# Weighting and adding expert results as two steps, and a bank-by-bank wait behind the row blocks

## The chip, the cores and the metric
The kernel runs on one core of a Trainium2 chip. The core has five engines that run in parallel, each in its own program order, and synchronise by semaphores: TensorE (PE, matrix products into the eight PSUM banks; its weight loads are shown as PEld), VectorE (DVE), ScalarE (ACT), GpSimd (POOL) and SyncE (SP, which issues DMA transfers; POOL issues indirect ones). The metric is the device time of one execution in microseconds. All tensors are float32.

## The reference
1,024 tokens (4 batches of 256) of 128 features pass through two gated layers:

```
x = x + tanh(g_xattn) * xattn(layernorm(x), ctx)      # local attention-free transformer block
x = x + tanh(g_ffn)   * moe(layernorm(x))             # mixture of 8 experts, top 2

moe(x): scores = x @ gate_w.T                         # 8 scores per token
        top 2 of 8, softmax over the two -> probs (0 for the other six)
        hidden_e = silu(x @ w1_e) * (x @ w2_e)        # 128 -> 256 features
        out_e    = hidden_e @ w3_e                    # 256 -> 128 features
        y        = sum over e of probs_e * out_e
```

The change touches only the mixture of experts, the second half of the work.

## The kernel before
All engines walk one list of steps (`STEPS`, L139). Each step has a place number in the tables of L67 to L117 (`STEP_AT`, `IN_AT`, `HID_AT`, `SUM_AT` and so on), the list is sorted by it, and each engine executes of each step the instructions that are its own. So the tables set the order of the work on every engine, and nothing overtakes within an engine.

The 1,024 tokens are handled in two halves.

The first half (512 tokens, "dense") goes through all eight experts. An expert is two units (u = 0 to 15) of 128 hidden features. "Unit in" (L1177) makes two products of 512 columns on PE, each of three matmuls (high and low parts of the operands, L974), one into an H1 bank (0 or 1), one into an H2 bank (2 or 3). "Hidden" takes the silu of the H1 bank on ACT (L912) and multiplies it by the H2 bank on DVE (L709). "Unit out" (L1195) multiplies hidden by w3 on PE (L1205) and sums an expert's two units in a Y bank (6 or 7). "Expert sum" (L712) is DVE's: it multiplies the expert's probabilities `pall` by the Y bank (L718) and adds the product to `acc` (L725). The probabilities come back from DRAM, spread over all partitions. The last unit is cut in two parts of 256 columns. Units 0 to 10 run ahead of the blocks described next, units 11 to 15 behind them (`SPLIT = 11`).

The second half (512 tokens) is routed: each token's two rows are scattered by POOL's indirect DMAs into blocks of 128 rows that share an expert (L444), SP loads them back in eight chunks of two blocks (L386), and fifteen blocks are computed. For a chunk PE transposes the rows (L1127), ACT copies the high part (L808), DVE makes the low part (L687). For a block: "block in" is three matmuls (L1143 to L1145) into bank 0 or 1; "block hidden" a silu on ACT (L890) and a product on DVE (L693); "block transposed" two transpositions on PE into bank 3 (L1154), copied out by ACT; "block out" the product with w3 into bank 2 (L1167), evicted by ACT into `ys` (L903). "Back" then is an indirect DMA of POOL that scatters the rows to `y_dram` (L450). When all fifteen have landed, SP reads the rows back into `yg` (L404) and DVE adds them to its tokens in "rows summed" (L700, L702). The results leave by three stores of SP (L406, L409, L411).

Ahead of the blocks POOL also computes the low parts of the expert weights (L425); those of experts 5, 6 and 7 follow POOL's scatters. Unit 10 needs that of expert 5, the first block all eight.

Unit 11 is the first unit behind the blocks and shares banks with them: bank 1 was a block's input bank, bank 3 the transposition's; unit 12 shares banks 0 and 2 with them. Before the change every unit from 11 on waits for all that the blocks do in any of these banks (L1183 to L1186). On PE the order at the two places that the change touches is

```
... unit out 7, unit out 8, unit in 10, chunk 0, unit out 9, chunk 1, block in 0, block in 1 ...
... block transposed 14, block out 13, unit out 10, block out 14, unit in 11, unit in 12, unit in 13, unit out 11, ...
```

and on DVE

```
... hidden 7, expert sum 0, 1, 2, hidden 8, expert sum 3, hidden 9, hidden 10, chunk 0, chunk 1, block hidden 0, 1, chunk 2 ...
... expert sum 5, hidden 14, rows summed, hidden 15, expert sum 6, expert sum 7
```

Of the kernel before, what the change touches and what calls it, by code (L numbers as in the profile page):

```python
# [49 lines left out]
ECH = EH // P  # L50
# [6 lines left out]
DENSE = TPB  # L57
SPLIT = 11
NB = (2 * HT * P + E * (P - 1)) // P
# [5 lines left out]


STEP_AT = {  # L67
    "x stats": (0, 1, 8, 20),
    "emb transposed": (2, 3, 26, 27),
    "emb": (5, 6, 21, 23),  # L70
    "keys and values": (7, 9, 29, 31),
    "key maximum": (11, 15, 37, 38),
    "query": (13, 18, 46, 47),
    "ek and ekv transposed": (14, 32, 48, 49),
    "emb + bo": (16, 35, 36, 54),
    "ekv": (19, 25, 44, 45),
    "aft": (22, 41, 62, 65),
    "xf again": (30, 132, 133, 134),
    "attention": (33, 57, 76, 83),
    "y": (34, 52, 70, 74),  # L80
    "z1 stats": (43, 59, 81, 85),
    "x + beta": (50, 51, 53, 75),
    "n1": (58, 64, 82, 87),
    "a": (63, 67, 86, 91),
    "feed forward 0": (68, 73, 92, 94),
    "a + b2": (69, 71, 90, 105),
    "feed forward 1": (77, 78, 95, 96),
    "feed forward 2": (84, 88, 103, 109),
    "z2 stats": (93, 98, 108, 114),
    "z2 times gamma": (97, 100, 110, 118),  # L90
    "x1": (99, 101, 113, 120),
    "xf": (102, 104, 116, 122),
    "xf transposed": (106, 107, 125, 129),
    "xf low": (111, 112, 142, 203),
    "scores": (119, 136),
    "top 2": (126, 135),
    "route": (127, 138),
    "probs transposed": (148,),
}

WEIGHTS_AT = {"band": 4, "exp": 10, "ew": 12, "gate low": 60, "order": 61, "rank": 153, "owners": 177}

HI_AT = [17, 24, 39, 40, 42, 55, 66, 89]
LO_AT = [28, 56, 72, 79, 80, 149, 172, 173]
IN_AT = [117, 123, 124, 147, 150, 159, 160, 161, 164, 165, 180, 276, 277, 278, 284, 287]
HID_AT = [115, 121, 130, 151, 154, 155, 157, 162, 170, 181, 182, 273, 274, 275, 280, 282]
OUT_AT = [128, 131, 156, 158, 166, 174, 175, 178, 179, 184, 270, 283, 288, 289, 290, 291]
SUM_AT = [163, 167, 168, 176, 271, 279, 285, 286]
SPREAD_AT = [137, 139, 140, 141, 143, 144, 145, 146]
LOAD_AT = [152, 169, 171, 210, 211, 213, 229, 236]  # L110
BACK_AT = [196, 197, 199, 209, 220, 221, 222, 226, 245, 263, 264, 265, 266, 292, 293]
CHUNK_AT = [183, 185, 190, 208, 224, 231, 240, 252]
BLOCK_IN_AT = [186, 187, 192, 200, 204, 214, 218, 227, 232, 238, 242, 247, 253, 257, 260]
BLOCK_HID_AT = [188, 189, 193, 198, 205, 212, 217, 225, 233, 237, 243, 248, 251, 256, 261]
BLOCK_T_AT = [191, 194, 201, 207, 215, 219, 230, 234, 239, 244, 249, 254, 258, 262, 268]
BLOCK_OUT_AT = [195, 202, 206, 216, 223, 228, 235, 241, 246, 250, 255, 259, 267, 269, 272]
ROWS_AT = [281]  # L117
HID_SLOTS = 4
BLOCK_SLOTS = 3
XG_SLOTS = 2 * CHUNK  # L120
# [5 lines left out]
def steps():  # L126

    timed = [(at, name, i) for name, ats in STEP_AT.items() for i, at in enumerate(ats)]
    timed += [(at, name, None) for name, at in WEIGHTS_AT.items()]
    for name, ats in (("weights high", HI_AT), ("weights low", LO_AT), ("unit in", IN_AT), ("hidden", HID_AT),  # L130
                      ("unit out", OUT_AT), ("expert sum", SUM_AT), ("spread", SPREAD_AT), ("load", LOAD_AT), ("chunk", CHUNK_AT),
                      ("block in", BLOCK_IN_AT), ("block hidden", BLOCK_HID_AT), ("block transposed", BLOCK_T_AT),
                      ("block out", BLOCK_OUT_AT),
                      ("back", BACK_AT), ("rows summed", ROWS_AT)):
        timed += [(at, name, i) for i, at in enumerate(ats)]
    return [(name, i) for _, name, i in sorted(timed, key=lambda t: t[0])]


STEPS = steps()  # L139


# [3 lines left out]
BLOCK_BANK, BLOCK_T_BANK, BLOCK_Y_BANK, CHUNK_BANK, RANK_BANK = [0, 1], 3, 2, 4, 5  # L145
# [21 lines left out]
def build(nc, x_in, ctx_in, ident_in, cols_in, rows_in, pos_in, wa_in, w1_in, w2_in, gate_in, experts_in, grid_in, blank_in, out):  # L167
    with ExitStack() as stack:
# [8 lines left out]
        x = sb("x", [P, TILES, D])  # L177
# [5 lines left out]
        gate = sb("gate", [P, E])  # L183
# [22 lines left out]
        emb = sb("emb", [P, TILES, D])  # L206
# [3 lines left out]
        y = sb("y", [P, B, T])  # L210
        n1 = sb("n1", [P, B, TPB, D])
# [3 lines left out]
        xf = sb("xf", [P, DENSE, TPB, D])  # L215
# [7 lines left out]
        top = sb("top", [P, HT, 8])  # L223
# [5 lines left out]
        weighed = sb("weighed", [P, 2, HT, E])  # L229
        probs = sb("probs", [P, HT, E])  # L230
        pT = sb("pT", [E, HALF])
        pall = sb("pall", [P, E, HALF])
# [58 lines left out]
        bhid_done, bhidT_done, first_done, rows_done = sem("bhid_done"), sem("bhidT_done"), sem("first_done"), sem("rows_done")  # L291
        hid_done, yp_done, acc_done = sem("hid_done"), sem("yp_done"), sem("acc_done")
# [19 lines left out]
        def parts(u):  # L312

            return (slice(0, T), slice(T, HALF)) if u == UNITS - 1 else (slice(0, HALF),)

        def y_bank(v, part):

            return bank[H1_BANK[(UNITS - ECH) % 2] if part else Y_BANK[v % 2]]
# [181 lines left out]
        def _(dve):  # L500
# [203 lines left out]
            def hidden(u):  # L704

                dve.wait_ge(h2_ready, u + 1)
                for i, cut in enumerate(parts(u)):
                    dve.wait_ge(silu_done, u + i + 1)
                    dve.tensor_tensor(hid[:, u % HID_SLOTS, cut], hid[:, u % HID_SLOTS, cut],  # L709
                                      bank[H2_BANK[u % 2]][:, cut], ALU.mult).then_inc(hid_done, 1)  # L710

            def add_expert(v):  # L712

                e = v
                dve.wait_ge(p_back[e // 2], 32)
                for i, cut in enumerate(parts(ECH * v + ECH - 1)):
                    dve.wait_ge(y_ready, ECH * (v + 1) + i)
                    dve.tensor_tensor(pall[:, e, cut], pall[:, e, cut], y_bank(v, i)[:, cut],  # L718
                                      ALU.mult).then_inc(yp_done, 1)
                    if e == 0:  # L720
                        dve.wait_ge(x1T_done, DENSE)
                    dve.wait_ge(yp_done, v + 1 + i)
                    if v:
                        dve.wait_ge(acc_done, v)
                    dve.tensor_tensor(acc[:, cut], acc[:, cut], pall[:, e, cut], ALU.add).then_inc(acc_done, 1)  # L725

            for step, i in STEPS:
# [51 lines left out]
                    add_rows()  # L779
                if step == "hidden":  # L780
                    hidden(i)
                if step == "expert sum":
                    add_expert(i)
                if step == "exp":

                    for r in range(TPB):
                        dve.wait_ge(band_done, TPB + r + 1)
                        dve.tensor_reduce(wmax[:, r:r + 1], pos[:, r, :], AX.X, ALU.max).then_inc(band_step, 1)
                    dve.wait_ge(band_step, TPB)
                    dve.tensor_scalar(wneg[:, :], wmax[:, :], -1.0, None, ALU.mult).then_inc(band_step, 1)  # L790
                    dve.wait_ge(ld_cols, 16)
                    dve.tensor_scalar(negbq[:, :], cols[:, C_BQ:C_BQ + 1], -1.0, None, ALU.mult).then_inc(consts_done, 1)
                    dve.wait_ge(gates_done, 2)
                    dve.tensor_scalar(halftf[:, :], tf[:, :], 0.5, None, ALU.mult).then_inc(consts_done, 1)
                    dve.tensor_scalar(neghalftf[:, :], tf[:, :], -0.5, None, ALU.mult).then_inc(consts_done, 1)
# [177 lines left out]
        def _(pe):  # L973
# [197 lines left out]
            def probsT():  # L1171
# [2 lines left out]
                    mm = pe.transpose(bank[PT_BANK][0:E, P * t:P * t + P], probs[:, t, :], ident[:, :])  # L1174
                mm.then_inc(pT_ready, 1)

            def expert_in(u):  # L1177

                e, c = divmod(u, ECH)
                pe.wait_ge(wlo_done, e + 1)  # L1180
                pe.wait_ge(xfTlo_done, DENSE)
                pe.wait_ge(x1T_done, DENSE)
                if u >= SPLIT:  # L1183
                    pe.wait_ge(bhid_done, NB)
                    pe.wait_ge(bhidT_done, NB)
                    pe.wait_ge(ys_done, NB)  # L1186
                for part, (banks, freed, ready) in enumerate(((H1_BANK, silu_done, h1_ready),
                                                              (H2_BANK, hid_done, h2_ready))):
                    if u >= 2:
                        pe.wait_ge(freed, u - 1)  # L1190
                    cut = slice(EH * part + P * c, EH * part + P * c + P)
                    product(bank[banks[u % 2]][:, :], ex_hi[:, e, cut], ex_lo[:, e, cut],
                            xfT_hi[:, :], xfT_lo[:, :]).then_inc(ready, 1)
# [131 lines left out]
```

## Time and profile before

| | us |
|---|---|
| median of three runs | 121.35 (121.08 to 121.58) |
| the profiled execution | 121.36 |
| its span, first to last instruction | 119.6 |
| PE busy | 106.6 (89%) |
| DVE busy | 82.6 (69%) |
| ACT busy | 64.4 (54%) |
| POOL busy | 49.7 (42%) |

The span is the stretch that the trace shows; 1.76 us of the execution lie around it. Busy shares are means over the whole span, so they tell which engine has most to do, not which wait counts at a given place. That is read from the chain of waits (the work that ended last, followed back from the end) and from the timeline. Times in the rows below are microseconds from the start of the span.

### The profile page before, as it was taken

How to read it: one execution, taken by the hardware profiler on the slowest of the kernel's cores; microseconds unless marked ns; L12 is line 12 of the kernel's file. 1: busy time of each engine (PE TensorE's matmuls, PEld its weight loads, DVE VectorE, ACT ScalarE, POOL GpSimd, SP SyncE). 2: the span in 40 equal slices, each digit the busy share in tenths (PEclk: the TensorE clock that was granted, in tenths of full speed). 3: DMA queues.
4: the chain of work that ended last, by engine and by line, in shares of the span. 5: the costliest groups of instructions: out<-in, count | busy, mean ns of one | idle time of the engine just before them, and what ended most of it. 6: DMA issues, size and time to landing. Idle time of an engine off the chain costs nothing.

```text
span 119.6 us, 2016 instructions
## 1 busy us (share of the span) xinstructions
PE 106.6 (89%) x580; PEld 83.5 (70%) x580; DVE 82.6 (69%) x272; ACT 64.4 (54%) x158; POOL 49.7 (42%) x64
## 2 busy tenths in 40 slices
PE   5675979799999999999999997689999999799970
PEld 5562759698999689986758841357888887587650
DVE  0879998969955957998986769965245434226982
ACT  0246756888877789458614230327688777342300
POOL 1446240959542332420007778700666666720000
PEclk9999999999999999999999999999999999999999
DMA  3889999000000000000009981670011111114022
GB/s 103 257 243 326 360 421 456 0 0 8 0 0 0 0 5 0 0 0 3 0 28 224 259 335 47 157 177 0 22 49 44 44 44 47 49 44 142 33 88 90
DMA packets 7595, 12.28 MB, mean 103 GB/s; under 512 B 1432, under 2 KB 4888, under 8 KB 7568
## 3 DMA queue, kind: packets, MB, share of 16 engines
q1 hardware_dynamic: 5984, 10.14, 25.8%
q0 software_dynamic: 736, 1.52, 3.7%
q10 hardware_dynamic: 864, 0.49, 1.5%
q8 instruction: 5, 0.08, 0.3%
q14 instruction: 6, 0.05, 0.1%
HBM read 10.09 MB, written 3.05 MB: 110 GB/s over the span
## 4 chain that ended last, share of the span: by engine, by line
PE 63%; DMA 8%; issue 7%; ACT 6%; POOL 5%; DVE 4%; SPq 3%; POOLq 1%; DVEq 0%
PE bank L1051 6%; PE bank L1065 6%; PE bank L1167 6%; DMA ex<-experts_in 5%; PE bank L1205 5%; PE bank L976 5%; PE bank L978 4%; PE bank L977 4%; POOL xg_dram L444 4%; DMA cx<-ctx_in 3%; PE bank L1143 3%; PE bank L1154 3%; PE bank L1145 3%; PE bank L1144 3%; PE bank L1019 3%
## 5 line engine op out<-in xcount | busy, mean ns | idle before, releaser
L419 POOL TENSOR_TENSOR rstd<-ve,mhalf 128x2 f32<-128x2 f32 x16 | 11.3, 703 | 25.5 <-DVE ve L513 25.4
L912 ACT ACTIVATE hid<-bank 128x512 f32<-128x512 f32 (+1 forms) x17 | 9.6, 572 | 19.5 <-PE bank L978 15.5
L1205 PE MATMUL bank<-hid,ex 128*128 128x512 f32 (+1 forms) x36 | 15.5, 552 | 1.6 <-DVE hid L709 1.6
L709 DVE TENSOR_TENSOR hid<-hid,bank 128x512 f32<-128x512 f32 (+1 forms) x17 | 10.9, 652 | 7.0 <-PE bank L978 6.6
L976 PE MATMUL bank<-xfT_hi,ex_hi 128*128 128x512 f32 x32 | 13.8, 432 | 1.0 <-ACT ys L903 0.7
L693 DVE TENSOR_TENSOR bhid<-bhid,bank 128x256 f32<-128x256 f32 x15 | 6.3, 422 | 10.1 <-ACT bhid L890 9.2
L444 POOL DMA_INDIRECT xg_dram<-xfs,pos_id x8 | 8.1, 1009 | 11.7 <-DVE pos_id L670 9.6
L978 PE MATMUL bank<-xfT_hi,ex_lo 128*128 128x512 f32 x32 | 12.6, 394 | 0.0
L977 PE MATMUL bank<-xfT_lo,ex_hi 128*128 128x512 f32 x32 | 12.6, 393 | 0.0
L450 POOL DMA_INDIRECT y_dram<-kv,hr x8 | 7.7, 961 | 11.0 <-ACT kv L903 11.0
L425 POOL TENSOR_TENSOR ex_lo<-ex,ex_hi 128x512 fp32r<-128x512 f32 x8 | 10.1, 1283 | 1.9 <-ACT ex_hi L808 1.9
L1205 PEld LDWEIGHTS bank<-hid,ex 128*128 128x128 f32 x36 | 6.3, 190 | 5.9 <-issue 4.2
L1167 PE MATMUL bank<-ex,bhidT 128*128 x60 | 9.6, 283 | 0.0
L725 DVE TENSOR_TENSOR acc<-acc,pall 128x512 f32<-128x512 f32 (+1 forms) x9 | 8.9, 992 | 0.4
L1167 PEld LDWEIGHTS bank<-ex,bhidT 128*128 128x128 f32 x60 | 7.8, 190 | 1.5 <-issue 1.4
L976 PEld LDWEIGHTS bank<-xfT_hi,ex_hi 128*128 128x128 f32 x32 | 6.0, 188 | 3.5 <-issue 1.3
L1065 PE MATMUL bank<-w,hr 128*128 128x128 f32 x64 | 8.5, 275 | 0.0
L890 ACT ACTIVATE bhid<-bank 128x256 f32<-128x256 f32 x15 | 5.8, 384 | 4.8 <-PE bank L1145 4.8
L1019 PE MATMUL bank<-ewT,kv 128*128 128x256 f32 x32 | 7.7, 383 | 0.3 <-issue 0.3
L450 POOL DMA_INDIRECT y_dram<-ys,hr x7 | 6.7, 957 | 3.0 <-ACT ys L903 3.0
L1051 PE MATMUL bank<-aT,w 128*128 128x256 f32 x32 | 7.8, 388 | 0.0
L1065 PEld LDWEIGHTS bank<-w,hr 128*128 128x128 f32 x64 | 7.8, 192 | 0.0
(146 smaller groups left out, 250.5 us busy)
## 6 DMA issues: line engine op xcount, KB each, us to landing
ex<-experts_in SPq DMA_DIRECT2D x4, 768.0 KB, 8.5
pall<-p_dram SPq DMA_DIRECT2D x8, 256.0 KB, 5.7
xg_dram<-blank_in SPq DMA_DIRECT2D x1, 975.0 KB, 12.2
hr<-xg_dram SPq DMA_DIRECT2D x7, 130.0 KB, 2.6
x<-x_in SPq DMA_DIRECT2D x4, 128.0 KB, 2.9
cx<-ctx_in SPq DMA_DIRECT2D x4, 128.0 KB, 3.5
w<-w_in SPq DMA_DIRECT2D x2, 256.0 KB, 3.5
yg<-y_dram SPq DMA_DIRECT2D x1, 512.0 KB, 3.1
```

Source lines behind the costliest of these rows:

```text
L419: pool.tensor_tensor(rstd[:, norm, tok(b)], ve[:, norm, tok(b)], mhalf[:, :], ALU.pow).then_inc(rstd_done[norm], 1)
L444: pool.indirect_dma_start(xg_dram[:, :], bass.IndirectOffsetOnAxis(pos_id[:, k, t:t + 1], 0), xfs[:, t, k, :], None).then_inc(spread_out, 16)
L450: pool.indirect_dma_start(y_dram[:, :], bass.IndirectOffsetOnAxis(gathered_row(j)[:, D + 1:D + 2].bitcast(U32), 0), expert_rows(j), None). ...
L709: dve.tensor_tensor(hid[:, u % HID_SLOTS, cut], hid[:, u % HID_SLOTS, cut], bank[H2_BANK[u % 2]][:, cut], ALU.mult).then_inc(hid_done, 1)
L976: pe.matmul(dst, w_hi, m_hi, start=first, stop=False)
L977: pe.matmul(dst, w_hi, m_lo, start=False, stop=False)
L978: return pe.matmul(dst, w_lo, m_hi, start=False, stop=last)
L1019: mm = pe.matmul(bank[MAIN[b]][:, T * k:T * k + T], kv[:, b, i, k, :], ewT[:, i, :], start=(i == 0), stop=(i == TPB - 1))
L1051: mm = pe.matmul(bank[[AUX, MAIN][s][b]][:, T * c:T * c + T], w1[:, cut], aT[:, b, :], start=True, stop=True)
L1065: mm = pe.matmul(bank[AUX[b]][:, cut], hr[:, b, c, cut], w2[:, c, :], start=False, stop=(c == HCH - 1))
L1167: mm = pe.matmul(bank[BLOCK_Y_BANK][:, 0:D], bhidT[:, u % BLOCK_SLOTS, c, :], weights_of(ex, u, cut), start=(c == 0), stop=(c == ECH - 1))
L1205: mm = pe.matmul(y_bank(v, i)[:, tokens], ex[:, v, cut], hid[:, u % HID_SLOTS, tokens], start=(c == 0), stop=(c == ECH - 1))
```

## The change
`add_expert` is cut in two steps. "Expert weighed" multiplies the probabilities by the Y bank, "expert sum" adds the product to `acc`; each has its own table of places, so that the two can be put apart. "exp" is cut in the same way, its last instructions on DVE being a step "constants" directly behind it. In PE's `expert_in` the wait for everything that the blocks do is replaced by `blocks_left`, which waits bank by bank, for units 11 and 12 alone.

```
-            def add_expert(v):
-                e = v
+            def weigh_expert(e):
                 dve.wait_ge(p_back[e // 2], 32)
-                for i, cut in enumerate(parts(ECH * v + ECH - 1)):
-                    dve.wait_ge(y_ready, ECH * (v + 1) + i)
-                    dve.tensor_tensor(pall[:, e, cut], pall[:, e, cut], y_bank(v, i)[:, cut], ALU.mult).then_inc(yp_done, 1)
-                    if e == 0:
-                        dve.wait_ge(x1T_done, DENSE)
-                    dve.wait_ge(yp_done, v + 1 + i)
-                    if v:
-                        dve.wait_ge(acc_done, v)
+                for i, cut in enumerate(parts(ECH * e + ECH - 1)):
+                    dve.wait_ge(y_ready, ECH * (e + 1) + i)
+                    dve.tensor_tensor(pall[:, e, cut], pall[:, e, cut], y_bank(e, i)[:, cut], ALU.mult).then_inc(yp_done, 1)
+
+            def add_expert(e):
+                if e == 0:
+                    dve.wait_ge(x1T_done, DENSE)
+                else:
+                    dve.wait_ge(acc_done, e)
+                for i, cut in enumerate(parts(ECH * e + ECH - 1)):
+                    dve.wait_ge(yp_done, e + 1 + i)
                     dve.tensor_tensor(acc[:, cut], acc[:, cut], pall[:, e, cut], ALU.add).then_inc(acc_done, 1)
...
+            def blocks_left(b):
+                if b in BLOCK_BANK:
+                    pe.wait_ge(bhid_done, NB - (NB - 1 - BLOCK_BANK.index(b)) % 2)
+                if b == BLOCK_T_BANK:
+                    pe.wait_ge(bhidT_done, NB)
+                if b == BLOCK_Y_BANK:
+                    pe.wait_ge(ys_done, NB)
...
             def expert_in(u):
...
-                if u >= SPLIT:
-                    pe.wait_ge(bhid_done, NB)
-                    pe.wait_ge(bhidT_done, NB)
-                    pe.wait_ge(ys_done, NB)
                 for part, (banks, freed, ready) in enumerate(...):
                     if u >= 2:
                         pe.wait_ge(freed, u - 1)
+                    if u in (SPLIT, SPLIT + 1):
+                        blocks_left(banks[u % 2])
```

Nearly all place numbers shift, because the list grew by nine entries; the order changes only as follows. ACT's, POOL's and SP's lists are the same as before, entry for entry.

```
PE   ... unit out 8, unit out 9, unit in 10, chunk 0, unit out 10, chunk 1, block in 0 ...
     ... block transposed 14, block out 13, unit in 11, block out 14, unit in 12, unit in 13, unit out 11 ...
DVE  ... hidden 7, weighed 0, sum 0, weighed 1, sum 1, hidden 8, weighed 2, hidden 9, weighed 3, hidden 10,
         chunk 0, chunk 1, sum 2, sum 3, block hidden 0, block hidden 1, chunk 2 ...
```

From expert 4 on each weighing is directly followed by its addition, as before.

## Rows read from the trace of the kernel before

**Rows 1.** Stretches of the trace: busy us of each engine (instructions), granted clock, DMA
```profile
82.00:101.00 19.00, 19.00 (x126) 16.05 (x124) 7.50 (x20) 14.26 (x44) 11.19 (x12) 1.00 0.12 39
...
76.80:78.20 1.40, 0.42 (x2) 0.18 (x2) 1.40 (x3) 0.38 (x1) 0.27 (x1) 1.00 1.03 239
```

**Rows 2.** Timeline ahead of the blocks: start, length, engine, line, operation [idle before]
```profile
73.22 1.10 PE L1205 MATMUL bank<-hid,ex 128*128 128x512 f32 x2 [0.55 <-DVE hid L709]
73.32 3.75 POOL L425 TENSOR_TENSOR ex_lo<-ex,ex_hi 128x512 fp32r<-128x512 f32 x3
73.70 3.92 DVE L725 TENSOR_TENSOR acc<-acc,pall 128x512 f32<-128x512 f32 x1
...
74.66 0.50 PE L976 MATMUL bank<-xfT_hi,ex_hi 128*128 128x512 f32 x1 [0.35 <-POOL ex_lo L425]
...
75.67 0.60 ACT L912 ACTIVATE hid<-bank 128x512 f32<-128x512 f32 x1 [4.02 <-PE bank L978]
...
75.92 0.40 PE L978 MATMUL bank<-xfT_hi,ex_lo 128*128 128x512 f32 x1
...
77.26 0.38 ACT L808 ACTIVATE xg_hi<-bank 128x256 fp32r<-128x256 f32 x1 [1.00 <-PE bank L1127]
77.55 1.27 DVE L709 TENSOR_TENSOR hid<-hid,bank 128x512 f32<-128x512 f32 x2
...
78.74 0.41 DVE L687 TENSOR_TENSOR xg_lo<-bank,xg_hi 128x256 fp32r<-128x256 f32 x1
...
80.16 0.42 DVE L687 TENSOR_TENSOR xg_lo<-bank,xg_hi 128x256 fp32r<-128x256 f32 x1 [1.01 <-ACT xg_hi L808]
...
80.93 0.42 DVE L693 TENSOR_TENSOR bhid<-bhid,bank 128x256 f32<-128x256 f32 x1 [0.34 <-ACT bhid L890]
```

**Rows 3.** Timeline of the end, the same columns
```profile
104.48 0.96 POOL L450 DMA_INDIRECT y_dram<-ys,hr  x1 [0.41 <-ACT ys L903]
...
108.34 0.33 SPq L404 DMA_DIRECT2D yg<-y_dram  x1
...
111.73 0.68 DVE L700 TENSOR_TENSOR x<-x,yg 128x512 f32<-128x512 f32 x1
...
114.31 0.69 DVE L718 TENSOR_TENSOR pall<-pall,bank 128x512 f32<-128x512 f32 x1 [0.51 <-PE bank L1205]
115.03 0.69 DVE L725 TENSOR_TENSOR acc<-acc,pall 128x512 f32<-128x512 f32 x1
...
116.88 0.42 DVE L725 TENSOR_TENSOR acc<-acc,pall 128x256 f32<-128x256 f32 x1
```

**Rows 4.** The chain that ended last: start, length, engine, what
```profile
78.28 1.12 PE bank L1205 x2
...
102.44 0.86 PE bank L1205 x2
...
103.84 0.38 ACT ys L903
...
104.46 0.47 PE bank L976
104.94 0.23 PE bank L977
```

**Rows 5.** DMA issues of the page: operation, count, KB each, us to landing
```profile
yg<-y_dram SPq DMA_DIRECT2D x1, 512.0 KB, 3.1
```

**Rows 6.** Timeline of DVE and POOL in the first layer, columns as in 2
```profile
23.48 1.29 POOL L425 TENSOR_TENSOR ex_lo<-ex,ex_hi 128x512 fp32r<-128x512 f32 x1
...
24.41 0.38 DVE L525 SCALAR_TENSOR_TENSOR shift<-mv,rstd 128x2 f32<-128x2 f32 x1
...
28.90 2.52 POOL L425 TENSOR_TENSOR ex_lo<-ex,ex_hi 128x512 fp32r<-128x512 f32 x2
29.57 0.29 DVE L566 TENSOR_TENSOR y<-y,bank 128x128 f32<-128x128 f32 x1
```

**Rows 7.** DVE's groups by line: shapes, count, busy us, mean ns, idle before
```profile
L525 DVE SCALAR_TENSOR_TENSOR shift<-mv,rstd 128x2 f32<-128x2 f32 x8 | 1.6, 196 | 2.6 <-POOL rstd L419 2.4
```

More of the change, by code:

```diff
@@ L67 @@
 STEP_AT = {
[L68 to L95, printed above, removed]
@@ L96 @@
-    "top 2": (126, 135),
-    "route": (127, 138),
-    "probs transposed": (148,),
-}
[L101 to L115, printed above, removed]
@@ L116 @@
-BLOCK_OUT_AT = [195, 202, 206, 216, 223, 228, 235, 241, 246, 250, 255, 259, 267, 269, 272]
-ROWS_AT = [281]
+    "x stats": (0, 1, 8, 21),
+    "emb transposed": (2, 3, 27, 28),
+    "emb": (5, 6, 22, 24),
+    "keys and values": (7, 9, 30, 32),
+    "key maximum": (12, 16, 38, 39),
+    "query": (14, 19, 47, 48),
+    "ek and ekv transposed": (15, 33, 49, 50),
+    "emb + bo": (17, 36, 37, 55),
+    "ekv": (20, 26, 45, 46),
+    "aft": (23, 42, 63, 66),
+    "xf again": (31, 133, 134, 135),
+    "attention": (34, 58, 77, 84),
@@ new lines @@
+    "y": (35, 53, 71, 75),
+    "z1 stats": (44, 60, 82, 86),
+    "x + beta": (51, 52, 54, 76),
+    "n1": (59, 65, 83, 88),
+    "a": (64, 68, 87, 92),
+    "feed forward 0": (69, 74, 93, 95),
+    "a + b2": (70, 72, 91, 106),
+    "feed forward 1": (78, 79, 96, 97),
+    "feed forward 2": (85, 89, 104, 110),
+    "z2 stats": (94, 99, 109, 115),
+    "z2 times gamma": (98, 101, 111, 119),
+    "x1": (100, 102, 114, 121),
+    "xf": (103, 105, 117, 123),
+    "xf transposed": (107, 108, 126, 130),
@@ new lines @@
+    "xf low": (112, 113, 143, 209),
+    "scores": (120, 137),
+    "top 2": (127, 136),
+    "route": (128, 139),
+    "probs transposed": (149,),
+}
+WEIGHTS_AT = {"band": 4, "exp": 10, "constants": 11, "ew": 13, "gate low": 61, "order": 62, "rank": 154, "owners": 181}
+HI_AT = [18, 25, 40, 41, 43, 56, 67, 90]
+LO_AT = [29, 57, 73, 80, 81, 150, 176, 177]
+IN_AT = [118, 124, 125, 148, 151, 160, 161, 162, 166, 167, 185, 278, 283, 284, 291, 296]
+HID_AT = [116, 122, 131, 152, 155, 156, 158, 163, 171, 173, 186, 280, 281, 282, 287, 289]
@@ new lines @@
+OUT_AT = [129, 132, 157, 159, 168, 178, 179, 182, 183, 184, 188, 290, 297, 298, 299, 300]
+SUM_AT = [165, 170, 192, 193, 277, 286, 293, 295]
+WEIGHED_AT = [164, 169, 172, 180, 276, 285, 292, 294]
+SPREAD_AT = [138, 140, 141, 142, 144, 145, 146, 147]
+LOAD_AT = [153, 174, 175, 216, 217, 219, 235, 242]
+BACK_AT = [202, 203, 205, 215, 226, 227, 228, 232, 251, 269, 270, 271, 272, 301, 302]
+CHUNK_AT = [187, 189, 196, 214, 230, 237, 246, 258]
+BLOCK_IN_AT = [190, 191, 198, 206, 210, 220, 224, 233, 238, 244, 248, 253, 259, 263, 266]
@@ L118 @@
+BLOCK_HID_AT = [194, 195, 199, 204, 211, 218, 223, 231, 239, 243, 249, 254, 257, 262, 267]
+BLOCK_T_AT = [197, 200, 207, 213, 221, 225, 236, 240, 245, 250, 255, 260, 264, 268, 274]
+BLOCK_OUT_AT = [201, 208, 212, 222, 229, 234, 241, 247, 252, 256, 261, 265, 273, 275, 279]
+ROWS_AT = [288]
 HID_SLOTS = 4
@@ L130, in steps @@
     for name, ats in (("weights high", HI_AT), ("weights low", LO_AT), ("unit in", IN_AT), ("hidden", HID_AT),
-                      ("unit out", OUT_AT), ("expert sum", SUM_AT), ("spread", SPREAD_AT), ("load", LOAD_AT), ("chunk", CHUNK_AT),
+                      ("unit out", OUT_AT), ("expert weighed", WEIGHED_AT), ("expert sum", SUM_AT), ("spread", SPREAD_AT), ("load", LOAD_AT), ("chunk", CHUNK_AT),
                       ("block in", BLOCK_IN_AT), ("block hidden", BLOCK_HID_AT), ("block transposed", BLOCK_T_AT),
@@ L710, in hidden @@
                                       bank[H2_BANK[u % 2]][:, cut], ALU.mult).then_inc(hid_done, 1)
-            def add_expert(v):
-                e = v
+            def weigh_expert(e):
                 dve.wait_ge(p_back[e // 2], 32)
-                for i, cut in enumerate(parts(ECH * v + ECH - 1)):
-                    dve.wait_ge(y_ready, ECH * (v + 1) + i)
-                    dve.tensor_tensor(pall[:, e, cut], pall[:, e, cut], y_bank(v, i)[:, cut],
+                for i, cut in enumerate(parts(ECH * e + ECH - 1)):
+                    dve.wait_ge(y_ready, ECH * (e + 1) + i)
+                    dve.tensor_tensor(pall[:, e, cut], pall[:, e, cut], y_bank(e, i)[:, cut],
                                       ALU.mult).then_inc(yp_done, 1)
-                    if e == 0:
-                        dve.wait_ge(x1T_done, DENSE)
-                    dve.wait_ge(yp_done, v + 1 + i)
-                    if v:
-                        dve.wait_ge(acc_done, v)
+            def add_expert(e):
[5 more added lines that the diff above has]
+                    dve.wait_ge(yp_done, e + 1 + i)
                     dve.tensor_tensor(acc[:, cut], acc[:, cut], pall[:, e, cut], ALU.add).then_inc(acc_done, 1)
@@ L781, in _ @@
                     hidden(i)
+                if step == "expert weighed":
+                    weigh_expert(i)
                 if step == "expert sum":
@@ L790, in _ @@
                     dve.tensor_scalar(wneg[:, :], wmax[:, :], -1.0, None, ALU.mult).then_inc(band_step, 1)
+                if step == "constants":
                     dve.wait_ge(ld_cols, 16)
```

## The prediction

> **What bounds the kernel now.** I read four views, in this order: the busy shares and the 40 slices of the page, the chain of waits over the whole span, the timeline of the two places where the diff changes an order, and the transfers. The slices show two places where TensorE (PE) is not full: around 74 to 79 us, ahead of the 15 row blocks, and from 104 us on. Between them, in the blocks, it is busy in every microsecond [rows 1], and the chain runs along it. Whatever moves the first block therefore moves all blocks alike; let d be that move (negative is earlier).
>
> The first place. The chain comes along GpSimd (POOL) to the low part of expert 5 and PE starts unit 10 at 74.66, when that is done. Unit 10 is complete on PE at 75.92 + 0.40 = 76.32 and its silu on ScalarE (ACT) at 76.27, but VectorE (DVE) multiplies hidden 9 and 10 only from 77.55, since the addition of expert 3 ahead of them takes 3.92 us; the same addition elsewhere takes 0.69 us [rows 2, 3]. It started at 73.70, with POOL inside three subtractions that last from 73.32 to 77.07 [rows 2]. "Unit out 9" waits for hidden 9, is the chain's next piece at 78.28 [rows 4], and the first block follows.
>
> The last place. Unit 11 starts at 104.46, 0.62 us after the last block's output product has ended, as it waits until ACT has emptied that block's bank (103.84 + 0.38 = 104.22) [rows 4]. The same eviction lets POOL send the last block's rows at 104.48; the read-back is issued at 108.34 and lands 3.1 us later, at 111.44 [rows 3, 5]. DVE, in order, reaches it at 111.73, so it had 0.29 us to spare; after the two row additions and hidden 15 it sits idle for 0.51 us until PE's unit out 13 is there, weighs expert 6 at 114.31 and ends at 117.30 [rows 3]. From 114.31 on every step is DVE's own.
>
> **The change, part by part.** Only DVE's and PE's orders change; the lists of ACT, POOL and SP stay as they were, one entry for one. Cutting "exp" in two changes no order on DVE (the constants still follow it directly) and costs nothing.
>
> (1) Additions 2 and 3 leave their place. DVE then goes: hidden 8, weigh 2, hidden 9, weigh 3, hidden 10. Each of these has one operand in a PSUM bank. Does POOL hold such an instruction as it held the addition? While POOL subtracted from 28.90 to 31.42, DVE multiplied y by a bank, started and done within 0.29 us; at 24.41, while POOL subtracted from 23.48 on, a shift with both operands in SBUF took 0.38 us and ended with it, where the eight of its line have a mean of 0.196 us [rows 6, 7]. So I take no hold. Hidden 9 takes the slot that addition 2 had, so weigh 3 is done at the latest when it was before, ahead of 73.70 [rows 2]. Hidden 10 starts when unit 10 is complete, 76.38, instead of after hidden 9 in the pair at 77.55.
>
> (2) Unit out 9 goes ahead of unit 10. PE idles 0.55 us before unit out 8 and 0.35 us before unit 10 [rows 2], 0.90 in all; unit out 9 takes 0.86 us, as every unit out [rows 4]. Hidden 8, no longer behind weigh 2 and addition 2, releases unit out 8 over 1 us earlier, so both fit and unit 10 stays at 74.66. Cost 0; without that cover it would be up to 0.86 us on the chain.
>
> (3) Unit out 10 goes from the end of the blocks to where unit out 9 was, behind chunk 0. It needs hidden 10, ready at 77.06, and starts 1.17 us before the old 78.28. Chunk 1 needs the low part of chunk 0: ACT has the high part at 77.64 [rows 2], DVE is now free, so the low part ends at 78.08 instead of 79.15. Chunk 1, block in 0 and block in 1 so come 1.1 us earlier.
>
> (4) What is late next: additions 2 and 3 stand behind chunk 1 on DVE, and block hidden 0, block hidden 1 and chunk 2 are queued behind them. The low part of chunk 1 starts at 80.16 - 1.1 = 79.06; a 256-column instruction lets the next one in after some 0.36 us, so addition 2 starts at 79.42, addition 3 0.72 us later (two dependent ones, as 114.31 and 115.03 [rows 3]), block hidden 0 another 0.62 us later, at 80.76. It was at 80.93 [rows 2]. Its silu would have been ready 1.1 us earlier, so the additions eat 0.93 of the 1.1 us: **d = -0.17**. PE waits about 1 us in front of the first block transposition. POOL has nothing to do there, so the additions last 0.69 us each. Bounds: d = -1.1 if they were free, d = +0.5 if hidden 10 had to wait for POOL after all (below).
>
> PE's wait of 1 us also touches its clock. In 76.8 to 78.2 us PE was busy for only 0.42 of 1.40 us, and the granted clock was 1.00, the 2.4 GHz level [rows 1]: a stall as long, right before the same blocks, brought no fall, and the sum goes without one (rival D has its price). The Trainium skill ("TensorE: Matmul & The Clock Gate", "What's actually happening") speaks against the change here: it says that the clock follows how busy TensorE has recently been and that an idle engine is put back to 1.2 GHz, by which the sum would be D's.
>
> (5) At the end, unit 11 takes the place of unit out 10 between block outputs 13 and 14, and waits for its first bank on the 14th block's hidden, for its second on the last transposed copy; both are there. Block out 14 is now behind 1.38 us of unit 11 (six matmuls at 0.23 us) instead of 0.86 us of unit out 10 [rows 4]: its eviction, the scatter, the read-back all move by 1.38 - 0.86 + d = **+0.35 us**. For PE it is a gain: 0.86 us of unit out 10, 0.62 us of waiting and d, together 1.65 us.
>
> (6) Which of the two counts? DVE stands at the row additions until the read-back lands, and hidden 15, expert 6 and expert 7 are behind it in order; PE's unit out 15 needs hidden 15. The read-back had 0.29 us to spare and DVE idled another 0.51 us afterwards, 0.80 in all. Landing 0.35 us later, it leaves 0.45 us of gain, less some 0.03 us for waking DVE. PE's lead of 1.65 us ends in a wait in front of unit out 15. So the end moves by 0.35 - 0.80 + 0.03 = **-0.42 us**. The profiled execution took 121.36 us, as the median of 121.35; 121.36 - 0.42 = **120.9 us**.
>
> **The rivals.**
> A: the additions or the read-back cost less than I think, and the end follows PE. For it: PE is the busiest engine and the removed waits lie on the chain. Against it: program order on DVE. If the additions were free (d = -1.1), the rows would land at 111.44 - 0.58, and the end would move by 0.52 - 1.1 - 0.80 + 0.03 = -1.35: 120.0 us. If the read-back alone were no limit, PE's 1.65 us would be the gain: 119.7 us.
> B, on the other side: DVE's multiplication hidden 10 is held by POOL's last subtraction, as the addition was. It would start at 77.10 instead of 76.38, everything in (3) to (6) moves by +0.72, d becomes +0.55, the read-back lands 1.07 us later and the end moves by +0.30: 121.7 us. It decides from the point where hidden 10 starts after 76.80 (d above +0.25). Against it stand the multiplications under POOL [rows 6].
> C: nothing that can be measured, as the chain up to 76.3 us is POOL's and the end hangs on the read-back: with d = +0.2 the end moves by -0.05: 121.3 us. That would take 0.4 us more in (4), say a slower pace of the two additions.
> D: the clock falls to its lower level, 1.2 GHz, after the new stall. The three matmuls of a block are 0.23 us apart at the upper level [rows 4], so a block costs 0.69 us more at half of it; two blocks until it rises again move d by +1.4 and the end to -0.42 + 1.4: 122.3 us. Against it: the row of the stall before [rows 1].
>
> **How the numbers follow.** Forecast 0.52 (its own range 120.5 to 121.2), A 0.25, B 0.10, C 0.10, D 0.03. A measurement of this kernel can tell about 0.5%, 0.6 us, from no change: faster means below 120.75, slower above 121.95. Faster: A and a quarter of the forecast, 0.38. Slower: D and a small part of B, 0.06. The rest, 0.56, within. The range goes from A's 120.0 to 121.6, just short of B, and leaves out the fastest corner of A, part of B, and D.
>
> **What would show it.** Right: the nine additions on DVE all near 0.69 us, none at 3.9; hidden 10 near 76.4; unit out 10 near 77.1; block hidden 0 near 80.8 with the additions directly ahead of it; PE idle for 1 us before the first block transposition; unit 11 directly behind block out 13; the last scatter some 0.35 us later than 104.48; the row additions waiting on the read-back with DVE idle before them, and no idle time on DVE before the weighing of expert 6. Wrong: hidden 10 starting at 77.1 (B); block hidden 0 before 80.3 (A); DVE not waiting at the row additions (A); any slice of the clock below 9 (D); a unit 10 that starts later than 74.66, for then (2) cost something.

## The result, and the profile after

The changed kernel takes 119.94 us (median of 6 runs, 119.42 to 122.65) against 121.47 us of the kernel before in the same runs (121.08 to 121.79); the ratio is 0.985, 95% interval 0.9814 to 0.9885, so about 1.8 us faster. The forecast was a gain of 0.4 us, 120.9. The direction was right, the size was not, and the median lies just below the range (120.0 to 121.6). The time is that of rival A's second price, "if the read-back alone were no limit": 119.7 us. (Medians are over all runs, ratios leave disturbed runs out.)

The profiled execution took 120.26 us, span 118.4. It is one of the slower ones, for a reason far ahead of the change: the load of the expert weights, on the chain of waits in both profiles, took longer. Start, length and what, of the chain of before and then of after:

```profile
8.10 6.46 DMA ex<-experts_in
```

```profile
7.91 7.29 DMA ex<-experts_in
```

All that follows is 0.64 us late in it, 0.73 us at POOL's last subtractions (74.05 instead of 73.32). Positions below are compared after taking these 0.73 us off.

The first place, timeline of the changed kernel (columns as in [rows 2]):

```profile
74.05 3.74 POOL L426 TENSOR_TENSOR ex_lo<-ex,ex_hi 128x512 fp32r<-128x512 f32 x3
75.38 0.50 PE L983 MATMUL bank<-xfT_hi,ex_hi 128*128 128x512 f32 x1 [0.35 <-POOL ex_lo L426]
77.08 0.69 DVE L710 TENSOR_TENSOR hid<-hid,bank 128x512 f32<-128x512 f32 x1 [2.97 <-PE bank L985]
77.96 1.05 PE L1219 MATMUL bank<-hid,ex 128*128 128x512 f32 x2
78.16 0.38 ACT L815 ACTIVATE xg_hi<-bank 128x256 fp32r<-128x256 f32 x1 [1.18 <-PE bank L1134]
...
80.35 1.41 DVE L729 TENSOR_TENSOR acc<-acc,pall 128x512 f32<-128x512 f32 x2
81.68 0.75 DVE L694 TENSOR_TENSOR bhid<-bhid,bank 128x256 f32<-128x256 f32 x2
82.14 0.44 PE L1161 MATMUL bank<-ident,bhid 128*128 128x128 f32 x2 [0.90 <-DVE bhid L694]
```

The addition of 3.92 us is gone [rows 2]. Hidden 10 starts the moment unit 10 is complete and runs under POOL's subtractions at its usual 0.69 us. But the two additions (80.35, 0.7 us each) stand in front of block hidden 0, and PE waits 0.90 us for it: 82.14 - 0.73 = 81.41, exactly where the first block transposition was before. What the front gave, the additions took.

The end, same columns:

```profile
102.91 0.48 PE L983 MATMUL bank<-xfT_hi,ex_hi 128*128 128x512 f32 x1
...
104.38 0.61 PE L1174 MATMUL bank<-ex,bhidT 128*128 x4
105.03 0.37 ACT L910 ACTIVATE ys<-bank,hr 128x128 f32<-128x128 f32 x1 [1.47 <-PE bank L1174]
105.67 0.96 POOL L451 DMA_INDIRECT y_dram<-ys,hr  x1 [0.88 <-ACT ys L910]
107.92 0.33 SPq L405 DMA_DIRECT2D yg<-y_dram  x1
...
111.16 0.69 DVE L701 TENSOR_TENSOR x<-x,yg 128x512 f32<-128x512 f32 x1 [0.26 <-DMA yg<-y_dram]
...
112.50 0.74 DVE L710 TENSOR_TENSOR hid<-hid,bank 128x256 f32<-128x256 f32 x2
...
113.30 0.69 DVE L718 TENSOR_TENSOR pall<-pall,bank 128x512 f32<-128x512 f32 x1
```

Unit 11 follows block out 13 directly, block out 14 and its eviction come 0.46 us later than before (105.03 - 0.73 against 103.84 [rows 4]), and so does the last scatter. Yet the read-back is issued 2.25 us after the scatter, where it was 3.86 us before (104.48 to 108.34 [rows 3]). The chain of the changed kernel runs through exactly these transfers:

```profile
105.67 2.24 DMA y_dram<-ys,hr
107.92 3.22 DMA yg<-y_dram
111.16 0.70 DVE x L701
```

DVE waits only 0.26 us at the row additions, and weighs expert 6 at 113.30 - 0.73 = 112.57 instead of 114.31, 1.74 us earlier.

Why was the landing (here: the time from the scatter's issue to the issue of the read-back, which waits for it) 1.6 us shorter? I read the DMA queues in stretches of 0.25 us. The kernel before, stretches from 105.75, 106.00, 107.00 and 107.50 (queue, kind: packets, MB, share of 16 engines):

```profile
q8 instruction: 1, 0.02, 36.0%
...
q0 software_dynamic: 22, 0.06, 72.3%
...
q0 software_dynamic: 1, 0.00, 11.0%
...
q0 software_dynamic: 1, 0.00, 0.6%
```

The changed kernel, from 107.00, 107.25 and 107.50:

```profile
q0 software_dynamic: 7, 0.03, 33.4%
...
q0 software_dynamic: 22, 0.04, 45.7%
...
q0 software_dynamic: 3, 0.00, 0.6%
```

q0 carries the scatter, in 32 packets: 16 of 4 KB and 16 of 4 bytes. In the changed kernel they pass within 0.75 us. Before, one packet of q8, an instruction fetch of 16 KB, goes ahead of them. It begins at 105.80 and lasts 1.44 us (36.0% of 16 DMA engines for 0.25 us), until 107.24; one 4 KB packet of the scatter begins only at 107.22, about a microsecond after the others. In the changed kernel the same fetch begins at 104.70, one scatter earlier. Theory "fetch": the last fetch of PE's program falls among the packets of the last scatter or misses them, and that made the landing. Rivals: "order" (the last two scatters are 1.83 instead of 1.37 us apart and so don't disturb one another) and "chance".

### The profile page after: what moved, and what is told of

Same layout as the page of the kernel before. It is cut to its first block, busy times and chain, and to the rows that moved or that the text cites. A ratio compares the mean times of both kernels' runs of the same rounds, so it can differ in the third digit from the quotient of the medians.

```text
span 118.4 us, 2012 instructions
## 1 busy us (share of the span) xinstructions
PE 107.6 (91%) x580; PEld 84.9 (72%) x580; DVE 79.2 (67%) x272; ACT 64.3 (54%) x158; POOL 49.8 (42%) x64
## 4 chain that ended last, share of the span: by engine, by line
PE 52%; DMA 18%; issue 7%; DVE 6%; ACT 6%; POOL 5%; SPq 3%; POOLq 1%; DVEq 0%
PE bank L1058 6%; DMA ex<-experts_in 6%; PE bank L1072 6%; PE bank L1174 5%; POOL xg_dram L445 4%; PE bank L1161 3%; DMA cx<-ctx_in 3%; PE bank L1026 3%; DMA yg<-y_dram 3%; PE bank L1150 3%; PE bank L1152 3%; PE bank L1151 3%; PE bank L983 2%; PE bank L984 2%; PE bank L985 2%
## 5 line engine op out<-in xcount | busy, mean ns | idle before, releaser
L1219 PE MATMUL bank<-hid,ex 128*128 128x512 f32 (+1 forms) x36 | 15.0, 548 | 0.0
L994 PE MATMUL bank<-embT,wa 128*128 128x256 f32 x24 | 7.2, 439 | 1.1 <-ACT embT L815 1.1
```

What stands on the lines that cost most here:

```text
L1219: mm = pe.matmul(y_bank(v, i)[:, tokens], ex[:, v, cut], hid[:, u % HID_SLOTS, tokens], start=(c == 0), stop=(c == ECH - 1))
```

## The experiments

**e1, the front alone.** Unit 11 goes back behind block out 14, and the wait for everything returns:

```
-                    if u in (SPLIT, SPLIT + 1):
-                        blocks_left(banks[u % 2])
+                if u >= SPLIT:
+                    pe.wait_ge(bhid_done, NB); pe.wait_ge(bhidT_done, NB); pe.wait_ge(ys_done, NB)
+STEPS = moved(STEPS, ("unit in", 11), ("block out", 14))
```

(`moved` puts a step directly behind another one. The code here and below shows the lines that differ, some of them joined into one.)

> The changed kernel with its end put back: unit 11 behind block out 14 and the wait for all that the blocks do. The front part stays (weighing and adding apart, units out 9 and 10 moved up, additions 2 and 3 behind chunk 1). By my sum with constant transfer times: the block phase starts as before or 0.2 us earlier, block out 14 comes 0.86 us earlier as unit out 10 is gone from in front of it, PE gains 0.86 us, the read-back lands 0.9 to 1.0 us earlier; DVE reaches the row additions 0.9 us earlier too; end -0.9 us against the kernel before, so about 120.5 us. If instead the end follows only the landing of the last scatter, which the changed order at the end brought forward by chance of the instruction fetch, this one gains 0.9 us or less; if the gain of the change lies in the bank-by-bank wait, it gains nothing beyond 0.3 us.

Measured: ratio 1.000 (0.9967 to 1.0033), median 121.70 us: no gain at all, where my sum had 0.9. The timeline of e1 at block out 14 shows why:

```profile
103.37 0.37 ACT L918 ACTIVATE ys<-bank,hr 128x128 f32<-128x128 f32 x1 [0.30 <-PE bank L1182]
...
104.00 0.71 PE L1182 MATMUL bank<-ex,bhidT 128*128 x4 [0.66 <-ACT ys L918]
```

Block out 14 writes the one bank that block out 13 used and waits until ACT has emptied it. Unit out 10 was not a cost there but the filler of that wait. Taking it away gains only if something else fills the place; in the changed kernel unit 11 does.

**e2, the bank-by-bank wait alone**, in the kernel before, all orders kept (`blocks_left` as in the change):

```
-                if u >= SPLIT:
-                    pe.wait_ge(bhid_done, NB); pe.wait_ge(bhidT_done, NB); pe.wait_ge(ys_done, NB)
+                    if u in (SPLIT, SPLIT + 1):
+                        blocks_left(banks[u % 2])
```

> The kernel before with the bank-by-bank wait alone, every order as before. PE's unit 11 no longer waits for the eviction of block 14: PE gains 0.62 us, the scatter does not move. My sum (end = landing of the read-back + a fixed row of DVE work, or PE): read-back as before at 111.4, end -0.6 us, about 120.8 us. If the last scatter is delayed by the fetch of PE's instructions, its landing moves only as far as that fetch does (some 0.5 us earlier): the same end. If the wait were free: 121.4 us.

Measured: ratio 0.9934 (0.9902 to 0.9966), 0.8 us faster. Timeline of e2:

```profile
73.83 3.75 POOL L425 TENSOR_TENSOR ex_lo<-ex,ex_hi 128x512 fp32r<-128x512 f32 x3
...
104.04 0.48 PE L976 MATMUL bank<-xfT_hi,ex_hi 128*128 128x512 f32 x1
```

Unit 11 starts at 104.04 in a profile that is 0.51 us late at POOL's subtractions, so 0.93 us earlier than before. The wait cost more than the 0.62 us that I had put down. Those were counted from the end of block out 14's product, but where nothing holds it the next product starts before that end (in the changed kernel at 104.75, after a block out 14 that lasts from 104.38 to 104.99). The last scatter of e2 landed in 2.24 us.

**e3, fewer PE waits.**

```
-                pe.wait_ge(wlo_done, e + 1)
-                pe.wait_ge(xfTlo_done, DENSE)
-                pe.wait_ge(x1T_done, DENSE)
+                if c == 0:
+                    pe.wait_ge(wlo_done, e + 1)
+                if u == 0:
+                    pe.wait_ge(xfTlo_done, DENSE); pe.wait_ge(x1T_done, DENSE)
```

> The changed kernel without 21 PE waits that earlier waits of PE already cover (units 1 to 15 no longer wait for xfT and x1T, odd units not for the low weights). No data, order or engine work changes. Theory fetch: PE's instructions are fetched in pieces of 16 KB, one after so many instructions; with 21 fewer in front, the last fetch comes some 1.5 to 2 us later, ahead of the packets of the last scatter instead of the one before it, as in the kernel before; the last scatter then takes 3 to 3.9 us instead of 2.24 us to land, and the end comes 0.5 to 1.5 us later than in the changed kernel: about 120.1 to 121.1 us. Theory order: the last scatter lands sooner since the two last scatters lie 1.83 instead of 1.37 us apart; then this one is as the changed kernel, 119.4 to 119.9 us, with 2.2 us to landing.

Measured: ratio 0.9895 (0.9839 to 0.9951), not told apart from the changed kernel. The fetch did move, but too far: it began at 107.3, 2.2 us after the issue of the last scatter (105.09), which landed in 2.25 us. It fell on the first packets of the read-back instead, the row of which in e3 is (operation, count, KB, us to landing)

```profile
yg<-y_dram SPq DMA_DIRECT2D x1, 512.0 KB, 3.8
```

against 3.1 before [rows 5]. DVE waited 0.89 us at the row additions there.

**e4, additions 2 and 3 in gaps of the blocks**, and **e6**, the same with 40 more PE instructions at the start. These are met waits, that is waits for a semaphore that has long had its value:

```
+STEPS = moved(STEPS, ("expert sum", 2), ("block hidden", 3))
+STEPS = moved(STEPS, ("expert sum", 3), ("block hidden", 4))
...
             pe.wait_ge(ld_ident, 16)
+            for _ in range(80):          # e6 only; two waits go into one instruction
+                pe.wait_ge(zeros_done, 1)
```

> The changed kernel with addition 2 behind block hidden 3 and addition 3 behind block hidden 4, where DVE idles 0.9 us each. If the two additions in front of block hidden 0 hold the blocks back, block hidden 0 starts right after its silu, 0.9 us earlier, all blocks and the end with it: 0.7 to 0.9 us below the changed kernel, about 118.8 us. If the first block waits for something else, or the landing of the last scatter does not follow the blocks: no gain.

> Additions 2 and 3 in gaps of the blocks (e4) with the same 40 PE instructions at the start. In e4 the blocks came 0.9 us earlier but the last scatter took 3.23 us to land, with a fetch in its packets, and DVE idled 1.17 us in front of the row additions. Theory fetch: landing 2.2 to 2.3 us, read-back 1 us earlier than in e4, that idle time 0.1 to 0.3 us, end 0.9 to 1.0 us below e4: about 118.2 us. Theory chance: as e4, 119.2 us.

Measured: e4 0.9791 (0.9739 to 0.9844), median 119.23; e6 0.980 (0.9746 to 0.9854), median 118.81. Both are the fastest here, though their intervals still touch that of the changed kernel. In the timeline of e4 block hidden 0 comes 3.82 us after hidden 10 starts, in the changed kernel 4.60 us:

```profile
76.82 0.69 DVE L719 TENSOR_TENSOR hid<-hid,bank 128x512 f32<-128x512 f32 x1 [2.97 <-PE bank L994]
...
80.64 0.42 DVE L703 TENSOR_TENSOR bhid<-bhid,bank 128x256 f32<-128x256 f32 x1 [0.44 <-ACT bhid L906]
```

So the additions did hold the first block, by 0.8 us. But e4's profiled execution lost it at the end: its fetch began at 105.4, 0.8 us after the last scatter's issue (104.64), the landing took 3.23 us, and DVE stood at the row additions:

```profile
111.05 0.69 DVE L710 TENSOR_TENSOR x<-x,yg 128x512 f32<-128x512 f32 x1 [1.17 <-DMA yg<-y_dram]
```

In e6 the last fetch is at 99.4, the scatter of 104.19 lands in 2.25 us, and the same row has no wait:

```profile
109.56 0.69 DVE L710 TENSOR_TENSOR x<-x,yg 128x512 f32<-128x512 f32 x1
```

The profiled executions took 119.99 and 118.76 us; the medians differ by 0.4 us, the ratios not at all, so in most timed runs of e4 the fetch cannot have cost this much.

**e5, the changed kernel with the 40 instructions.**

> The changed kernel with 40 more PE instructions (80 waits that are long met) at the start, where PE idles: nothing is computed otherwise, but every later fetch of PE's instructions comes about 40 instructions earlier, the last one some 3.5 us, well ahead of the last two scatters. Theory fetch: the last scatter lands 2.2 to 2.3 us after its issue in the profile, the read-back takes 3.1 to 3.3 us, and the times lie at the lower end of the changed kernel's, 119.3 to 119.7 us. Theory chance (landing varies without the fetch): landing anywhere from 2.2 to 3.9 us, times spread as the changed kernel's.

Measured: ratio 0.9862 (0.9815 to 0.991), landing 2.25 us, read-back 3.2 us, as theory fetch has it for the profile; the times (119.16 to 120.37) spread as those of the changed kernel. All five fetches of q8 came earlier, at 20.9, 36.4, 59.5, 86.3 and 99.6 instead of 25.0, 43.6, 71.3, 90.5 and 104.7, while those of the other instruction queue, q14, moved by at most 1.2 us within the span; the whole end of this profile is 1.1 us earlier (last scatter at 104.58 instead of 105.67). So q8 is PE's.

**e7 and e11, a fetch aimed at the last scatter**: e3 with 16 and with 8 met waits at the start (as in e6).

> The kernel of e3 with 8 PE instructions (16 met waits) at the start, 13 fewer than the changed kernel in front of the last fetch. In e3 (21 fewer) that fetch came 2.2 us after the issue of the last scatter, in the changed kernel 1.1 us before it; at 13 fewer it should come 0.5 to 1.3 us after it, among its packets. Theory fetch: landing 3.2 to 3.9 us, the row additions wait 1 us longer than in the changed kernel, end 0.9 to 1.4 us later: 120.4 to 121.0 us. Theory chance: as the changed kernel, 119.4 to 119.9 us, landing 2.2 us.

> The kernel of e3 with 4 PE instructions added at the start, 17 fewer than the changed kernel ahead of the last fetch, between e7 (fetch 0.8 us before the issue of the last scatter) and e3 (2.2 us after). Theory fetch: it falls 0.3 to 1.6 us after the issue, 3.2 to 3.9 us to the read-back, DVE idle 1 us or more before the row additions, about 120.5 us. Theory chance: 2.2 us, about 119.5 us.

Both missed: the fetch began 0.7 us before the issue in e7 and 2.1 us after it in e11, both landed in 2.25 us; 0.9896 (0.9853 to 0.9939) for e7, 119.69 us in one run of e11. The fetch moves by 1.7 us against the last scatter between programs with the same PE instructions (changed kernel and e4), and by 0.5 to 0.6 us between two profiles of one kernel (e9, e10), so it could not be aimed that closely. Hits at will were not shown.

**e8, the read-back held.**

```
                     sp.wait_ge(y_out, 16 * NB)
+                    sp.dma_start(wmax[:, :], grid_in[:, 0:TPB]).then_inc(held, 16)
+                    sp.wait_ge(held, 16)
```

> The changed kernel with the read-back held: when the last scatter has landed, SP first loads one small tile that nothing uses any more and waits for it, some 2 us, so that from the scatter's issue to the read-back's issue it takes about 4.2 us, a little more than the 3.86 us in the profile of before. If the forecast failed only by the landing time that it took over from that profile, its formula now holds: end = landing of the read-back + DVE's row of work, 1.7 to 2.0 us later than the changed kernel, 121.2 to 121.6 us, no faster than the kernel before, and DVE idles about 2 us in front of the row additions. If PE sets the end whatever the read-back does: 119.5 to 119.9 us.

Measured: ratio 1.001 (0.9976 to 1.0045). The gain is gone. The scatter, at 105.02, lands in 2.25 us, the small load adds 1.60, together 3.85 us, by luck what the profile of before had. The profiled execution took 121.01 us; the forecast, made for 3.86 us, was 120.9. The median of the timed runs is 121.60, at the upper end of the first case of the expectation. The forecast's 0.42 us would be a ratio of 0.9965, just outside the interval, so the timed runs are about 0.5 us slower than its sum. The timeline of e8:

```profile
107.27 0.35 SPq L406 DMA_DIRECT2D wmax<-grid_in  x1
108.87 0.32 SPq L408 DMA_DIRECT2D yg<-y_dram  x1
...
112.06 0.69 DVE L704 TENSOR_TENSOR x<-x,yg 128x512 f32<-128x512 f32 x1 [1.81 <-DMA yg<-y_dram]
```

**e9 and e10, both kernels once more**, unchanged.

> The kernel before, once more: is the slow landing of its last scatter (3.86 us) part of the kernel or of that one execution? Theory fetch with jitter: the last fetch of PE's instructions falls 0.3 to 1.6 us behind the issue of the last scatter in some executions only; where it does, 3.2 to 3.9 us to the read-back's issue, where it does not, 2.2 to 2.3 us; the end stays at 121.0 to 121.8 us either way, as the read-back is not what DVE waits for. Theory order: 3.8 to 3.9 us again.

> The changed kernel, once more. Theory fetch with jitter: 2.2 to 2.3 us from scatter to read-back where the fetch misses the last scatter (end about 119.4), 3.2 to 3.9 us where it hits (DVE idle 1 us or more in front of the row additions, end about 120.4). Theory order: 2.2 us again.

Measured, in one run each: e9 121.68 us, fetch 0.8 us after the issue, 2.84 us to the read-back's issue; e10 119.49 us, fetch 0.4 us before, 2.25 us. DVE still waited for PE in e9:

```profile
114.62 0.69 DVE L718 TENSOR_TENSOR pall<-pall,bank 128x512 f32<-128x512 f32 x1 [0.48 <-PE bank L1205]
```

All thirteen profiles (begin and, where it matters, end of PE's last fetch against the issue of the last scatter; landing, from that issue to the read-back's, in e8 to the held load's):

| | fetch begins, us | fetch ends, us | landing, us |
|---|---|---|---|
| before | +1.3 | +2.76 | 3.86 |
| e1 | +1.3 | +2.21 | 3.31 |
| e4 | +0.8 | +2.13 | 3.23 |
| e9 (before) | +0.8 | +1.74 | 2.84 |
| e2, e10 (after), e7, e8, after | -0.1, -0.4, -0.7, -0.9, -1.0 | | 2.24 to 2.25 |
| e6, e5 | -4.8, -5.0 | | 2.25 |
| e11, e3 | +2.1, +2.2 | | 2.24, 2.25 |

Order falls: e9 and e2 have the same 1.37 us between the last scatters, and landed in 2.84 and 2.24 us. e1 and the kernel before too have 1.37 us, but e4 has the 1.83 us of the changed kernel and landed late. What sorts all thirteen is the fetch: the four late landings are the four with a fetch 0.8 to 1.3 us after the issue, still under way when the scatter's packets pass (from 1.54 us after the issue on).

The packets, read in stretches of 0.02 us, show the wait itself. In each of the four, one 4 KB packet of the scatter begins only when the fetch ends, to within 0.15 us (before 107.22 against 107.24, e1 107.58 against 107.59, e4 106.75 against 106.77, e9 106.55 against 106.40), and in all four the read-back is issued 1.10 us after that end. In seven of the other nine the fetch holds a packet of an earlier scatter in the same way, in the changed kernel of the last but one (105.77 against 105.62), for which the read-back does not have to wait longer. In e3 and e11 it comes after the scatter's packets. So the end of the fetch gives the size of each late landing. That is still no intervention: no run put a fetch there at will. That a late landing costs the time, e8 did show by intervention.

## Why the prediction was wrong

(1) Right: all nine additions of the changed kernel take 0.69 us or less, now that none of them stands beside POOL's subtractions; hidden 10 ran under POOL unheld (rival B out).

(2) Right: unit 10 still starts with POOL's low part, with the same 0.35 us before it.

(3) and (4) Right in kind, d was 0.0 instead of -0.17. The 0.17 us are chunk 0's: its high part was begun at 78.16 - 0.73 = 77.43, not 77.26, since its rows landed later. Block hidden 0 stood behind the additions as I said, and e4 shows their price, 0.8 us for 0.93 in the sum. No slice of the clock fell: the row PEclk of the changed kernel's page is 9 throughout, with PE's stall of 0.90 us in it, and in the stall itself (81.24 to 82.14, PE busy for 0.00 us) the granted clock was 1.00, the 2.4 GHz level (rival D out). The prediction let the Trainium skill ("TensorE: Matmul & The Clock Gate", "What's actually happening") speak for D. That went too far: the page makes the clock follow how busy TensorE has recently been, and here PE was busy right up to the stall.

(5) The last scatter's issue moved by +0.46 us (sum: +0.35). For PE the sum of 1.65 us was near (expert 6 is weighed 1.74 us earlier), its parts were not: the wait is worth 0.93 us (e2), unit out 10's 0.86 us are worth nothing by themselves (e1), as they covered the wait of block out 14 for its bank, and are gained only because unit 11 now covers it.

(5) and (6), the read-back: this step failed. The prediction has it that the scatter and "the read-back all move by 1.38 - 0.86 + d", +0.35 us, with the landing taken over from the profile of before as if it were constant. The read-back's issue moved by 107.92 - 0.73 - 108.34 = -1.15 us instead. The landing was 3.86 us before, of which some 1.6 us went with a fetch of PE's instructions that held one of the scatter's packets (by the table and the packets; not produced at will); in the changed kernel it is 2.25 us. The time that looked like a DMA's duration was one execution's collision. With 2.25 us the rows would have landed at 109.8 in the profile of before, 1.9 us instead of 0.29 us ahead of DVE, and the same formula leaves PE's gain as the bound: rival A, second price. The range began at A's first price, 120.0, and left the second out. e8 gives the landing back: its profile takes 121.01 us, near the forecast, and its timed runs lose the whole gain.

The kernel before was not slow for that landing: e9 landed 1 us sooner than the first profile and was no faster, because there DVE still waited for PE (0.48 us before expert 6). So the 1.8 us of the change are PE's: 0.93 us of the wait, which e2 shows alone (0.8 us in its timed runs), and 0.86 us of unit out 10, which no run shows alone. The shorter landing is what let both reach the end. In the changed kernel's profile the two limits meet. DVE waits 0.26 us for the read-back, as the forecast said it would, ends hidden 15 at 112.50 + 0.74 = 113.24, and finds expert 6's bank ready 0.06 us later. So a landing that is longer again costs time at once, as in e8.

That the fetch comes earlier against the last scatter in the changed kernel fits with PE, which now has unit 11 behind it when block out 14 runs; this was not tested. What spreads the fetch by 0.5 to 0.6 us between two profiles of one kernel was not settled, nor in how many timed runs it holds the last scatter.

## What to carry to other kernels

Before a transfer's time is put into a sum as a bound, look at its packets and at a second profile: of the landing of 3.86 us here, 1.6 us were one packet that began only behind a fetch, and nine other profiles had 2.25 us. An instruction between two that share a bank may be filler: before counting its removal as a gain, look at what the next one waits for. An addition with both operands in SBUF is best put where GpSimd is idle and the next instruction of its own engine is not yet awaited: in the gaps of the blocks (e4, e6), not in front of the first one.

## What the hardware showed

PE's program is fetched over the kernel's own time, five times 16 KB, the last of these fetches taking 0.93 to 1.46 us. A scatter whose packets begin 0.2 to 0.8 us after the begin of a fetch, while it lasts, lands 0.6 to 1.6 us later, two of its 32 packets coming after all the others (before, e1, e4, e9). The Trainium skill ("Runtime: NRT & Kernel Launch", "Instruction fetch mechanics") says that the sequencer fetches blocks of 16 KB by a DMA queue of its own and that crossing a block is mostly hidden; the size agrees (0.02 MB in each row), and hidden it is for PE, which shows no idle time in the fetch of 105.80 to 107.24, but not for the transfer beside it. Which of the 16 DMA engines carries a packet the profile does not tell; that the late packet shares one with the fetch is inferred from its start at the fetch's end.

Met waits are not free of consequence either: 40 more instructions at the start, in idle time, moved the last fetch from 1.0 to 5.0 us ahead of the last scatter (e5).
